# Two row-half products per block in place of one product with zero blocks, in the first attention

### What does this kernel compute?

```python
def _L0_xattn_ref(q, k, v):
    B, C, N = q.shape              # 8, 512, 2048
    H, dh = 8, C // 8              # 8 heads of 64
    qh = q.transpose(0, 2, 1).reshape(B, N, H, dh)
    kh = k.transpose(0, 2, 1).reshape(B, N, H, dh)
    vh = v.transpose(0, 2, 1).reshape(B, N, H, dh)
    qh = jax.nn.softmax(qh, axis=3)
    kh = jax.nn.softmax(kh, axis=1)
    kvs = jnp.einsum('bnhd,bnhe->bhde', kh, vh)
    out = jnp.einsum('bnhd,bhde->bnhe', qh, kvs)
    return out.transpose(0, 2, 3, 1).reshape(B, C, N)

x = x + _L0_xattn_ref(_layernorm(x), ctx, ctx)        # the change is in here
x = x + _L0_ffn_ref(_layernorm(x), route_w, A, Bw)
x = x + _L1_xattn_ref(_layernorm(x), ctx)
x = x + _L1_ffn_ref(_layernorm(x), W, b, A, B, gate_w, gate_b)
```

### What does the change do?

`kv` loses its zero blocks: both heads now keep their 64x64 block in the columns 0 to 63 and the ones in column 64, head 0 in partitions 0 to 63 and head 1 in 64 to 127. Each of the 16 blocks is multiplied in two products, one per head, each with 64 rows of the stationary operand and 65 moving columns. The results of the two heads go to two PSUM banks; a pair of banks holds seven blocks, so there are again six fills, now in pairs of 7, 7 and 2 blocks. Four fills stand before the first half of scores and two before the second half, as before. VectorE's instructions keep their number (six reciprocals, six multiplications per tile), with 448 or 128 elements per partition in place of 384 or 128.

```diff
@@ -42,8 +42,9 @@
 ER = E * R
 EPS = 1e-5
 RING = 4
-NUM = 2 * HD + 2
-NUM_FILLS = [3, 3, 3, 3, 3, 1]
+NUM = HD + 1
+NUM_GROUPS = [7, 7, 2]
+NUM_FILLS = 2 * len(NUM_GROUPS)
 MAXR = 64
 NG = 4
 RANKS = (8, 16, 32, 64)
@@ -279,7 +280,7 @@
     shift1 = sb("shift1", [P, 3])
     shift = sb("shift", [P, 3])
     fence = sb("fence", [P, 1])
-    rden = sb("rden", [P, DC, 2])
+    rden = sb("rden", [P, 2, DC])
     route = sb("route", [P, 4, E])
     ncmax = sb("ncmax", [P, 1])
     csum = sb("csum", [P, 2])
@@ -343,7 +344,6 @@
     w0_loaded = [sem(f"w0_loaded{k}") for k in range(NQ)]
     w_high = sem("w0_high")
     w_low = sem("w0_low")
-    kv_blank = sem("kv_blank")
 
     LN1, LN2, LN3 = 0, 1, 2
 
@@ -357,6 +357,10 @@
 
     def here(slot, offset):
         return 0 <= slot.n + offset < tiles
+
+    def num_span(k):
+
+        return sum(NUM_GROUPS[:k // 2]), NUM_GROUPS[k // 2]
 
     with nc.Block() as block:
 
@@ -767,29 +771,29 @@
                 else:
 
                     base = steps.before("num", slot)
-                    starts = [sum(NUM_FILLS[:k]) for k in range(len(NUM_FILLS))]
 
                     def num_block(k):
 
-                        n = NUM_FILLS[k]
-                        return wbank.bank("num", slot, k)[:, 0:n * NUM].rearrange("p (c m) -> p c m", c=n)
+                        c, n = num_span(k)
+                        return c, n, wbank.bank("num", slot, k)[:, 0:n * NUM].rearrange("p (c m) -> p c m", c=n)
 
                     def reciprocals(k):
                         wbank.wait_filled(dve, "num", slot, k)
-                        nc.vector.reciprocal(rden[:, starts[k]:starts[k] + NUM_FILLS[k], :],
-                                             num_block(k)[:, :, 2 * HD:NUM]).then_inc(steps.sem, 1)
+                        c, n, block = num_block(k)
+                        nc.vector.reciprocal(rden[:, k % 2, c:c + n], block[:, :, HD]).then_inc(steps.sem, 1)
 
 
                     reciprocals(0)
-                    for k, (c, n) in enumerate(zip(starts, NUM_FILLS)):
+                    for k in range(NUM_FILLS):
                         if k == RING - 1:
                             splits()
-                        if k + 1 < len(NUM_FILLS):
+                        if k + 1 < NUM_FILLS:
                             reciprocals(k + 1)
                         dve.wait_ge(steps.sem, base + k + 1)
-                        nc.vector.tensor_tensor(work_a[:, c:c + n, :].rearrange("p c (h m) -> p c h m", h=2),
-                                                num_block(k)[:, :, 0:2 * HD].rearrange("p c (h m) -> p c h m", h=2),
-                                                rden[:, c:c + n, :].unsqueeze(3).broadcast_to([P, n, 2, HD]),
+                        c, n, block = num_block(k)
+                        head = slice(k % 2 * HD, (k % 2 + 1) * HD)
+                        nc.vector.tensor_tensor(work_a[:, c:c + n, head], block[:, :, 0:HD],
+                                                rden[:, k % 2, c:c + n].unsqueeze(2).broadcast_to([P, n, HD]),
                                                 ALU.mult).then_inc(wbank.sem("num", slot, k), 1)
                 if here(slot, -2):
                     par = (slot.n - 2) // TPB % 2
@@ -814,7 +818,7 @@
                     wbank.wait_filled(dve, "kvs", slot)
                     kvb = wbank.bank("kvs", slot)
                     nc.vector.tensor_scalar(kv[0:HD, par, 0:HD], kvb[0:HD, 0:HD], rkv[0:HD], None, ALU.mult)
-                    nc.vector.tensor_scalar(kv[HD:P, par, HD:2 * HD], kvb[HD:P, HD:2 * HD], rkv[HD:P], None, ALU.mult
+                    nc.vector.tensor_scalar(kv[HD:P, par, 0:HD], kvb[HD:P, HD:2 * HD], rkv[HD:P], None, ALU.mult
                                             ).then_inc(wbank.sem("kvs", slot), 1)
                 if here(slot, -2):
                     low("probT", slot, probT, 1, scale=PS)
@@ -887,10 +891,7 @@
                     split_w(range(W_EARLY))
 
             nc.vector.memset(tmax[:], 0.0).then_inc(tmax_blank, 1)
-            nc.vector.memset(kv[:], 0.0).then_inc(kv_blank, 1)
-            dve.wait_ge(kv_blank, 1)
-            nc.vector.memset(kv[0:HD, :, 2 * HD:2 * HD + 1], 1.0)
-            nc.vector.memset(kv[HD:P, :, 2 * HD + 1:NUM], 1.0)
+            nc.vector.memset(kv[:, :, HD:NUM], 1.0)
             dve.wait_ge(const_ready, 1)
             for s in range(first, TPB):
                 stages(Slot(s))
@@ -935,16 +936,20 @@
                     if not here(slot, 0):
                         return
                     for k in fills:
-                        b = wbank.take(pe, "num", slot, k)
-                        for m in range(NUM_FILLS[k]):
-                            c = sum(NUM_FILLS[:k]) + m
-                            last = nc.tensor.matmul(b[:, m * NUM:(m + 1) * NUM], work_b[:, c * P:(c + 1) * P],
-                                                    kv[:, slot.n % 2, :], start=True, stop=True)
-                        last.then_inc(wbank.filled.sem, 1)
-
-
-
-                num(range(RING))
+                        banks = [wbank.take(pe, "num", slot, k + h) for h in range(2)]
+                        first_c, n = num_span(k)
+                        for m in range(n):
+                            c = first_c + m
+                            for h, b in enumerate(banks):
+                                rows = slice(h * HD, (h + 1) * HD)
+                                last = nc.tensor.matmul(b[:, m * NUM:(m + 1) * NUM], work_b[rows, c * P:(c + 1) * P],
+                                                        kv[rows, slot.n % 2, :], start=True, stop=True)
+                                if m == n - 1:
+                                    last.then_inc(wbank.filled.sem, 1)
+
+
+
+                num(range(0, RING, 2))
                 if here(slot, -2):
 
                     par = (slot.n - 2) // TPB % 2
@@ -956,12 +961,12 @@
                                              stop=(blocks == DC), done=done)
 
                     scores(0, DC // 2)
-                num(range(RING, len(NUM_FILLS)))
+                num(range(RING, NUM_FILLS, 2))
                 if here(slot, -2):
                     scores(DC // 2, DC).then_inc(tbank.filled.sem, 1)
                 if here(slot, 0):
 
-                    wbank.wait_read(pe, "num", slot, len(NUM_FILLS) - 1)
+                    wbank.wait_read(pe, "num", slot, NUM_FILLS - 1)
                     transposed(wbank, "attn1", slot, lambda c: work_a[:, c, :])
                 if here(slot, -1):
                     pe.wait_ge(wh_ready.sem, wh_ready.after("down", slot))
```

### What did one profiled run look like?

One profiled execution on the slowest core, in us unless ns is written; L12 is line 12 of the kernel. 1 busy time (PEld: TensorE's weight loads), 2 busy tenths in 40 slices (PEclk: granted clock), 3 DMA queues, 4 the chain that ended last, 5 costly groups with the idle time before them and its releaser, 6 DMA issues. The chain is left out here.

```text
span 3064.8 us, 45759 instructions
## 1 busy us (share of the span) xinstructions
PE 2877.8 (94%) x17600; PEld 1676.2 (55%) x17600; DVE 1586.2 (52%) x3444; ACT 972.4 (32%) x1541; POOL 159.2 (5%) x619
## 2 busy tenths in 40 slices
PE   3889899998989999899869999999999999999999
PEld 2666566566666566566434544545445445445444
DVE  5787878788787878878563222222222222222221
ACT  4554536365464545534351001011011010110110
POOL 0000000000000000000000000000000000000000
PEclk7999999999999999999979999999999999999999
DMA  7224234152422425124161111011011011011010
GB/s 277 75 97 173 83 112 171 70 206 76 164 112 87 170 96 206 49 97 165 55 213 56 42 42 55 28 56 56 28 56 56 28 56 56 28 56 49 35 42 28
DMA packets 58782, 276.35 MB, mean 90 GB/s; under 512 B 4611, under 2 KB 4611, under 8 KB 33539
## 3 DMA queue, kind: packets, MB, share of 16 engines
q1 hardware_dynamic: 58566, 273.33, 24.0%
HBM read 206.20 MB, written 67.11 MB: 89 GB/s over the span
## 5 line engine op out<-in xcount | busy, mean ns | idle before, releaser
L185 PE MATMUL bw_bank<-wt,lnT 128*128 128x512 f16 x4608 | 1013.1, 380 | 1.7 <-DVE wt L172 1.6
L185 PEld LDWEIGHTS bw_bank<-wt,lnT 128*128 128x128 f16 x4608 | 451.2, 98 | 536.7 <-DVE wt L172 3.7
L1246 DVE SCALAR_TENSOR_TENSOR xt<-bw_bank,unscale,xt 128x512 f32<-128x512 f32 x128 | 93.2, 749 | 895.1 <-PE bw_bank L1359 895.1
L185 PE MATMUL w_bank<-ctxN,probT 128*128 128x512 f16 x1536 | 339.0, 381 | 3.3 <-DVE xt L652 1.9
L185 PE MATMUL bw_bank<-w,lnT 128*128 128x512 f16 x1536 | 337.3, 379 | 0.0
L1229 ACT ACTIVATE lnT<-bt_bank 128x512 f16<-128x512 f32 x128 | 66.5, 603 | 662.5 <-PE bt_bank L1388 662.5
L185 PEld LDWEIGHTS w_bank<-ctxN,probT 128*128 128x128 f16 x1536 | 149.5, 98 | 200.0 <-DVE xt L652 15.6
L185 PEld LDWEIGHTS bw_bank<-w,lnT 128*128 128x128 f16 x1536 | 148.3, 98 | 174.1 <-issue 0.8
L185 PE MATMUL t_bank<-ctxT,ln3T 128*128 128x512 f16 x768 | 170.7, 379 | 4.7 <-DVE expT L642 2.8
L185 PE MATMUL t_bank<-w,ln3T 128*128 128x512 f16 x768 | 171.0, 379 | 4.0 <-DVE expT L642 4.0
L652 DVE TENSOR_TENSOR xt<-w_bank,xt 128x512 f32<-128x512 f32 x256 | 158.9, 682 | 2.7 <-PE w_bank L912 2.4
(11 more groups left out here) (160 smaller groups left out, 3373.4 us busy)
## 6 DMA issues: line engine op xcount, KB each, us to landing
xt<-x SPq DMA_DIRECT2D x64, 1024.0 KB, 7.0
crow<-c_rows SPq DMA_DIRECT2D x32, 1024.0 KB, 5.0
ctxN<-c_rows SPq DMA_DIRECT2D x32, 1024.0 KB, 5.3
x<-xt SPq DMA_DIRECT2D x32, 1024.0 KB, 4.6
out<-xt SPq DMA_DIRECT2D x32, 1024.0 KB, 5.5
w<-c_cols SPq DMA_DIRECT2D x16, 1024.0 KB, 9.0
ctxT<-c_cols SPq DMA_DIRECT2D x16, 1024.0 KB, 8.7
ln2T<-w SPq DMA_DIRECT2D x32, 512.0 KB, 6.0
```

What stands on the lines that cost most here:

```text
L185: last = nc.tensor.matmul(dst, left(hl, c), right(hr, c), start=(c == 0 and n == 0), stop=(stop and c == blocks - 1 and n == 2))
L1246: nc.vector.scalar_tensor_tensor(part, wbank.bank("main", slot, k)[:], unscale[:, 0:1], part, ALU.mult, ALU.add).then_inc(wbank.sem("main" ...
```

### What were the times without the change?

| | before |
|---|---|
| time, median of three runs | 3065.78 us (3065.12 to 3067.76) |
| span of the profiled execution | 3064.8 us |
| mean granted TensorE clock | 0.974 |
| TensorE matmul busy | 2877.8 us (94%) |
| TensorE weight loads busy | 1676.2 us (55%) |
| VectorE busy | 1586.2 us (52%) |
| ScalarE busy | 972.4 us (32%) |

### Faster or slower?

Run time stayed within half a per cent, up by 0.44%.

| | before | after |
|---|---|---|
| time, median | 3065.78 us (3064.52 to 3068.75, 5 runs) | 3079.18 us (3077.88 to 3082.43, 5 runs) |
| ratio, 95% interval | | 1.0044 [1.0032, 1.0055] |
| span of the profiled execution | 3064.8 us | 3079.9 us (its own time 3081.72 us) |
| mean granted TensorE clock in that execution | 0.974 | 0.968 |
| TensorE matmul busy | 2877.8 us | 2905.3 us |

The account below looks back on a forecast made before the run. TensorE was taken as the bound of the first pass (95.02 of 100 us busy). Overlapping loads (+4 us) and array changes (5 to 15 us) gave a likeliest +14 us: 3080 us, range 3043 to 3180 us.

Parts of the forecast that it names:

- TensorE's added time is end time: First pass: TensorE, busy 95.02 of 100 us, is the bound, so its time saved or added counts as end time.
- Weight loads already run about as long as matmuls, so halving the columns frees nothing: Product with kv: an f32 load occupies the load path 90 to 112 ns, so the some 55 us saving is lost.
- The halves overlap, with a loss: 232 ns per block against 224, +4 us: Blocks of the kv product: loads of both row halves overlap fully, four spacings of 58 ns, +4 us over 512 blocks.
- the forecast without overlap: Blocks of the kv product: loads don't overlap, a block takes 4 x 112 = 448 ns, +115 us, 3180 us.
- Changing between whole and half array, 5 to 15 us, a guess: Two bursts per tile: switching between whole and half array twice in each may add some 5 to 15 us.

### Why was the prediction right in the total, and where its terms were off?

The measured outcome, 13.4 us slower, was forecast as 14 us. The main cause is the edge of each burst. A burst is a run of these products (two per block, one for each half of the array's rows) with no other matmul in between, and a slot is the work on one tile. In a slot in which TensorE doesn't wait, every burst in row halves costs 0.252 us, in going from the whole array to halves and back. With two bursts per tile, of 14 and 2 blocks, such a slot grew from 41.82 to 42.33 us; with one burst put back to the whole array it was 42.07; with the bursts cut into five the stretch around them grew by 1.26 us, while the same five bursts in the whole array added nothing. Over 32 tiles this is 0.505 x 32 = 16 us before what waits hide. In the whole kernel it is shown for the 14 of 31 slots that ran at full clock, 6.8 us; the other 17, with the waits, grew by 9.0 us, and how these divide between edges and clock stays open.

- *TensorE's added time is end time.* Half right. In the 14 of 31 slots that ran at full clock nearly all of it showed (6.8 us of 14 x 0.505 = 7.1). In slots where TensorE waits for VectorE or ScalarE the edges shortened those waits: in one such slot the stretch from the start of the burst to the scores product that follows it was no longer than before (4.55 against 4.65 us).
- *Weight loads already run about as long as matmuls, so halving the columns frees nothing.* Right in its result. With 65 columns and the whole array the spacing of the matmuls was 111 ns, with 130 columns it had been 112. That it is the load which holds the pace there, and not another fixed cost of each f32 load and matmul, is argued; no run separates the two. A load of 64 rows lasted 192 ns, one of 128 rows 191. The Trainium skill, "TensorE: Matmul & The Clock Gate", LDWEIGHTS (loading the stationary operand), says that a load's time goes with its columns and not with its rows; the two durations agree.
- *The halves overlap, with a loss: 232 ns per block against 224, +4 us.* The overlap was right, the loss was not there: 223 ns. The 232 ns came from a spacing of 58 ns, read off a burst of 48 f16 matmuls that took 2.84 us. Reckoned as the f32 burst was, with the mean length of one such matmul (219 ns), that spacing is (2840 - 219) / 47 = 55.8 ns, and four of them are 223 ns: the rows of before forecast no loss. The second head's matmul starts 0.01 us after the first's. What overlap is worth was measured too: with two products per block in the whole array, where nothing runs side by side and no edges occur, the kernel took 3155.13 us, 76 us more than the changed one and 89 more than before; the forecast without overlap was 115 more, as if no wait hid any of it. The row of before with the 219 ns (busy us, mean ns | idle before):

```profile
L185 PE MATMUL w_bank<-w,expT 128*128 128x128 f16 x528 | 31.3, 219 | 0.0
```

- *Changing between whole and half array, 5 to 15 us, a guess.* The right term, just over the top of its size: 16 us in full. The first matmul in halves starts 0.20 us after the start of the last transpose, which was about 0.11 at the same point before the change. Before, the burst's first load started 0.11 us ahead of its matmul, under the transposes; now the load path stands idle for 0.17 us, nothing shown releases it, and load and matmul start together. The Trainium skill, "TensorEngine Tiling (Array Packing)", Key Properties, says that changing the tiling mode drains TensorE and that different tiles load and multiply in parallel. This trace agrees with the second (starts 0.01 us apart); for the first it shows a pause, 0.252 us for a way in and out together, and not what the array does in it.
- *What the prediction left out: the clock.* The granted clock was at its lower level (1.2 GHz) for 81.9 us between 150 and 1500 us against 54.6 before, and for 78.5 in a second profile. In one slot with waits it fell right after the long burst in row halves, 0.86 us of waiting within it, and half of the scores product took 7.04 us instead of 5.35; but a later wait of 0.90 us went away, and the slot grew only from 44.76 to 45.28 us. With the long burst put back to the whole array the lower level held for 54.6 us again, and the kernel took 3072.05 us (ratio to before 1.0019, [1.0010, 1.0028]); with the short burst put back it held for 81.9 us, and the kernel took 3079.17 us. That these 7 us are the price of the clock is not shown: of these two kernels, the trace with 81.9 us is of a run of 3073.55 us, the fastest of its kernel, the one with 54.6 us of a run of 3075.96 us, the slowest of its own, and both have slots without waits of 42.07 us. In the slots with waits after 150 us the two traces differ by 2.9 us.

The total came out so close by luck in its terms: the loss inside the blocks (4 us) was not there, and the edges, put at about 10 us, are 16 in full. In the slots with waits, moreover, edges went into the waits and time at the lower clock level, which was not foreseen, came on top.

### What carries over to other kernels?

Before cutting a product's moving columns, ask whether they alone set its pace: here 65 columns kept the spacing of 130 (111 ns against 112), so fewer columns and twice the loads could at best stay level. Row halves do run side by side, but every entry and exit has a price (0.252 us together here), so gather what runs in halves into few long bursts, and price the edges in a slot without waits. Then look at the granted clock in the slots with waits, but take its price from the length of the whole slot: a product that ran 1.69 us longer at the lower level lengthened its slot by 0.52 us, edges included.

### What was not expected of the hardware?

Two matmuls in different row halves started 0.01 us apart and their loads too, at the full pace of one. The edge was the same to about a hundredth (0.25 us per burst) whether a burst had 2 blocks or 14, and whether a single matmul or 24 stood between bursts. In one slot the granted clock fell after row halves where it had stayed at 1.00 with the whole array, at shorter waits of TensorE in sum (0.86 us against 0.56 + 0.98); the same kernel's second profile did not show the fall there.
